# Patch products in six pieces, begun one image ahead and partly placed in the attention's tail

## The chip, the cores and the metric

One of the cores of a Trainium2 chip runs the whole program. The metric is the device time of that core in microseconds: 19424.55 us, the median of three runs of the kernel before (19423.96 to 19429.6). A lower time is better.

## The reference, cut to what matters

Sixty-four images of 3 x 224 x 224 go through one block of a vision transformer. Each image is cut into 196 patches of 768 numbers; a linear layer makes 192 numbers of each; two learned rows stand ahead of them, so an image is a sequence of 198 tokens.

```python
hidden = einsum('npd,hd->nph', patches, W_lin) + b_lin       # 196 x 768 times 768 x 192
h = concat([cls_tok, cls_token, hidden], axis=1)              # 198 x 192 for each image
h = h + attention(layernorm(h))                               # 12 heads of 16
h = h + expert_mlp(layernorm(h))                              # 16 experts, top 96 of 192 features
```

Attention is the usual one: query, key and value from the normalised tokens, scores, softmax over the keys, the weighted values, an output projection. The expert part sorts, for every token and each of 16 experts, 192 gate features, takes the best 96, gathers the token's features by them, and runs a small gated network on each. Everything is float32.

## The kernel before, in words

There are two stages, one after the other. The first, the image stage, runs once for each of the 64 images and stores the tokens `h` to memory. The second, the expert stage, runs over 99 tiles of 128 tokens. The change touches only the first. The rest of this section is about it.

An image's 198 tokens are handled as two halves (`j`) of 99. Each engine has its own list of instructions, written out by hand, with a loop over images (two images a turn on TensorE, VectorE and the DMA queue of SP, one on ScalarE and GpSimd); the engines meet by semaphores. No planner orders anything: what stands first in an engine's list runs first, and an instruction that waits holds up all that stand behind it on its engine.

Per image, TensorE (L444 to L578) does the following, in this order.

1. Turns the normalised tokens `a_x` (four transposes, L526) into bank 1; ScalarE copies them to `a_xT` (L846).
2. Query and key products of head groups 0 and 1 (`qk`, L466), into banks 2 and 3. VectorE biases and scales the queries (L1262), ScalarE the keys (L850).
3. Scores of group 0 (`scores`, L479: four heads in four banks 4 to 7, each head on its own 32 rows of the array). Then the query and key products of group 2 and the values (L539).
4. For each group, VectorE takes the minimum of the scores over the keys (`least`, L1268); TensorE turns these (`turn_max`, L489), VectorE subtracts them from the queries (`less_max`, L1273), TensorE makes the scores again with keys in the partitions (`scores_turned`, L504), ScalarE takes exps of them (L857), and TensorE multiplies them with the values (`pv`, L519). These steps of three groups are interleaved.
5. Between them stand the patch products of the next image (`patches`, L450 and L452): for each half, one product with the three learned rows (`sel` times `rows3`, L450) and six chunks of 128 of the 768 patch numbers (L452), all summed in bank 1. They stand in four groups of three chunks: after `scores(1)`, after `scores(2)`, after `scores_turned(0)`, after `scores_turned(1)`.
6. The tail. ScalarE copies the weighted values out of PSUM (`copy_pv`, L841); TensorE turns them back (six transposes, L562); VectorE divides by the softmax sum (L1297, L1298); TensorE turns the result `o_sb` (four transposes, L568); ScalarE copies it (L862); TensorE projects (eight loads, L576); VectorE adds the tokens and writes `hout` (L1305); SP stores it.

Each float32 product is shown in the trace as two weight loads and two matmuls, so that a chunk is two loads and a group of three chunks six; a transpose is one.

VectorE copies the next image's tokens out of bank 1 and takes their mean and variance (`hidden_stats`, L1246 to L1249) after the last `less_max`; GpSimd makes the reciprocal root (L1165, L1167); VectorE normalises (`hidden_norm`, L1254) after the division of L1298. So the next image's tokens are turned only when this image's projection has been issued.

The images lie in `space` in two buffers (`xin`, by parity). SP (`store_image`, L362) waits for an image's `hout`, stores it, and then loads the image two further on into the buffer that has come free (L356).

Of the kernel before, what the change touches and what calls it, by code (L numbers as in the profile page):

```python
# [28 lines left out]
IMAGES, SEQ, HALF = 64, 198, 99  # L29
D, DC = 192, 96  # L30
PATCH, PK = 768, 6
# [50 lines left out]
def build(nc, a, out):  # L82

    with ExitStack() as ctx:  # L84
# [6 lines left out]
        banks = [ctx.enter_context(nc.psum_tensor(f"bank{i}", [128, 512], F32)) for i in range(3)]  # L91
# [8 lines left out]
        ident = sb("ident", [128, 128])  # L100
# [65 lines left out]
        a_x = sb("a_x", [HALF, 2, D])  # L166
# [179 lines left out]
        def _(sp):  # L346
# [8 lines left out]
            def load_image(n, par):  # L355
                sp.dma_start(xin[:, par, :, :], xin_v[bass.ds(n, 1), :, :, :].rearrange(  # L356
                    "n p c s -> (n p) c s")).then_inc(s_xin[par], 16)
# [1 line left out]
            load_image(0, 0)  # L359
            load_image(1, 1)  # L360

            def store_image(n, par, last):  # L362
                after(sa_out, n + 1)
                sp.dma_start(h1[bass.ds(n * SEQ, SEQ), :].rearrange("(j p) d -> p j d", j=2),
                             hout[:, :, :]).then_inc(s_h1, 16)
                if not last:
                    load_image(n + 2, par)

            with sp.Fori(0, IMAGES // 2 - 1) as m:
                store_image(m * 2, 0, False)  # L370
                store_image(m * 2 + 1, 1, False)
            store_image(IMAGES - 2, 0, True)
            store_image(IMAGES - 1, 1, True)
            sp.wait_ge(s_h1, 16 * IMAGES)

            def load_tile(t):
# [48 lines left out]
        def _(pe):  # L425
# [15 lines left out]
            ins.then_inc(s_pt, 1)  # L441
            pe.wait_ge(s_gw, 1)

            def patches(par, k, j, chunks):  # L444

                if chunks[0] == 0 and j == 0:
                    pe.wait_ge(s_xin[par], (k + 1) * 16)
                o = banks[1][0:HALF, j * D:(j + 1) * D]
                if chunks[0] == 0:
                    mm(o, sel[:, j * HALF:(j + 1) * HALF], rows3[:, :], start=True, stop=False)  # L450
                for c in chunks:
                    ins = mm(o, xin[:, par, c, j * HALF:(j + 1) * HALF], w_patch[:, c, :],  # L452
                             start=False, stop=(c == PK - 1))
                if chunks[-1] == PK - 1 and j == 1:
                    ins.then_inc(sa_h, 1)

            def image(n, next_par=None, next_k=None):

                def next_patches(j, chunks):
                    if next_par is not None:  # L460
                        patches(next_par, next_k, j, chunks)

                def qk(g, bank):
                    for qk in range(2):
# [55 lines left out]
                                     start=(jk == 0), stop=(jk == 1), tile_position=(0, r))  # L520
                    ins.then_inc(sa_pv, 1)

                pe.wait_ge(sa_x, n * 2 + 2)
                for c in range(2):
                    for j in range(2):
                        ins = tr(banks[1][0:DC, (2 * c + j) * HALF:(2 * c + j + 1) * HALF],  # L526
                                 a_x[:, j, c * DC:(c + 1) * DC], ident[0:HALF, 0:HALF])
                ins.then_inc(sa_t, 1)
                pe.wait_ge(sa_xT, n + 1)
                qk(0, 2)  # L530
                qk(1, 3)
# [8 lines left out]
                                 start=(c == 0), stop=(c == 1))  # L540
                ins.then_inc(sa_v, 1)
                scores(1)
                next_patches(0, (0, 1, 2))
                pe.wait_ge(sa_va, n + 1)
                turn_max(0)
                scores(2)
                next_patches(0, (3, 4, 5))
                turn_max(1)
                scores_turned(0)
                next_patches(1, (0, 1, 2))  # L550
                turn_max(2)
                scores_turned(1)
                next_patches(1, (3, 4, 5))
                pv(0)
                scores_turned(2)
                pv(1)
                pv(2)

                pe.wait_ge(sa_oq, n * 2 + 2)
                for j in range(2):  # L560
                    for g in range(3):
                        ins = tr(banks[4 + j][0:HALF, g * 128:(g + 1) * 128],  # L562
                                 qT[:, g, j * HALF:(j + 1) * HALF], ident[:, :])
                    ins.then_inc(sa_ob, 1)
                pe.wait_ge(sa_o, n * 2 + 2)
                for c in range(2):
                    for j in range(2):
                        ins = tr(banks[2][0:DC, (2 * c + j) * HALF:(2 * c + j + 1) * HALF],  # L568
                                 o_sb[:, j, c * DC:(c + 1) * DC], ident[0:HALF, 0:HALF])
                ins.then_inc(sa_ot, 1)  # L570
                pe.wait_ge(sa_oT, n + 1)
                for j in range(2):
                    o = banks[0][0:HALF, j * D:(j + 1) * D]
# [3 lines left out]
                                 start=(c == 0), stop=(c == 1))  # L577
                ins.then_inc(sa_y, 1)  # L578

            patches(0, 0, 0, range(PK))  # L580
            patches(0, 0, 1, range(PK))
            with pe.Fori(0, IMAGES // 2 - 1) as m:
                image(m * 2, 1, m)
                image(m * 2 + 1, 0, m + 1)
            image(IMAGES - 2, 1, IMAGES // 2 - 1)
            image(IMAGES - 1)
            pe.wait_ge(sa_out, IMAGES)


# [241 lines left out]
        def _(act):  # L831
# [9 lines left out]
                af(qT[:, g:g + groups, :].rearrange("p g s -> p (g s)"), banks[2 + g // 2][:, 0:groups * SEQ],  # L841
                   ACT.Copy).then_inc(sa_oq, 1)

            def image(n):
                act.wait_ge(sa_t, n + 1)
                af(a_xT[0:DC, :, :].rearrange("p c s -> p (c s)"), banks[1][0:DC, 0:2 * SEQ],  # L846
                   ACT.Copy).then_inc(sa_xT, 1)
                for g in range(3):
                    act.wait_ge(sa_q, n * 3 + (g + 1))
                    af(kT[:, g, :], banks[(2, 3, 0)[g]][:, SEQ:2 * SEQ], ACT.Identity,  # L850
                       bias=b_qk[:, 1, g:g + 1]).then_inc(sa_k, 1)

                for h in range(HEADS):
                    act.wait_ge(sa_s2, n * HEADS + (h + 1))
                    if h == 8:
                        act.wait_ge(sa_pv, n * 3 + 1)
                    af(eT[:, h % 8, :, :].rearrange("p j s -> p (j s)"), banks[4 + h % 4][0:HALF, 0:2 * SEQ],  # L857
                       ACT.Exp, scale=-1.0).then_inc(sa_e, 1)
                copy_pv(n, 0, 2)
                copy_pv(n, 2, 1)  # L860
                act.wait_ge(sa_ot, n + 1)
                af(oT[0:DC, :, :].rearrange("p c s -> p (c s)"), banks[2][0:DC, 0:2 * SEQ],  # L862
                   ACT.Copy).then_inc(sa_oT, 1)

            with act.Fori(0, IMAGES) as n:
                image(n)


            def turned(no, dst, scale=1.0):
# [325 lines left out]
        def _(dve):  # L1195
# [61 lines left out]
            def image(n, par, more=True):  # L1257
# [33 lines left out]
                less_max(2)  # L1291
                if more:
                    hidden_stats(n + 1, 1 - par)
                for j in range(2):
                    dve.wait_ge(sa_ob, n * 2 + (j + 1))
                    ov = banks[4 + j][0:HALF, 0:HEADS * 32].rearrange("p (h w) -> p h w", w=32)
                    link(ve.reciprocal(rc[:, j, :].rearrange("p (h o) -> p h o", o=1), ov[:, :, HD:HD + 1]))  # L1297
                    ve.tensor_tensor(o_sb[:, j, :].rearrange("p (h d) -> p h d", d=HD), ov[:, :, 0:HD],  # L1298
                                     rc[:, j, :].rearrange("p (h o) -> p h o", o=1).broadcast_to(
                                         [HALF, HEADS, HD]), ALU.mult).then_inc(sa_o, 1)  # L1300
                if more:
                    hidden_norm(n + 1, 1 - par)
                dve.wait_ge(sa_y, n + 1)
                dve.wait_ge(s_h1, n * 16)
                ve.tensor_tensor(hout[:, :, :].rearrange("p j d -> p (j d)"), banks[0][0:HALF, 0:2 * D],  # L1305
# [164 lines left out]
```

## Time and profile before

| What | Value |
|---|---|
| median of three runs | 19424.55 us |
| profiled execution, its own time | 19436.06 us |
| its span (first to last instruction) | 19433.9 us |
| TensorE (PE) busy | 16330.1 us, 84% |
| VectorE (DVE) busy | 17842.7 us, 92% |
| ScalarE (ACT) busy | 14303.1 us, 74% |
| GpSimd (POOL) busy | 9643.0 us, 50% |
| mean granted clock of TensorE | 0.874 |

Busy shares are means over the whole span. PE is the matmuls, PEld the weight loads of TensorE, which overlap with them; SPq is the DMA queue of SP. The granted clock is 1.00 at 2.4 GHz and 0.50 at 1.2 GHz. In a timeline each row is a run of like instructions: start, length, engine, line of the kernel, operation, what is written and read, how many, and in brackets how long the engine was idle before and what ended that. "Issue" as the releaser means that the profile shows nothing that the engine waited for.

### The profile page before, as it was taken

The page shows a single profiled execution, that of the slowest core. Times are in us where ns is not written, and L with a number is a line of the kernel's source. Part 1 is how long each engine was busy: PE and PEld are TensorE (multiplying, and loading weights), DVE is VectorE, ACT ScalarE, POOL GpSimd, SP SyncE. Part 2 cuts the span into 40 slices and gives each one's busy share as a digit, 9 for nine tenths or more (in the row PEclk, how much of TensorE's full clock was granted, in tenths as well). Part 3 has the DMA queues.
Part 4 walks back from the last instruction along what each step waited for, and adds up shares of the span by engine and source line. Part 5 has one row for each costly group of instructions (what it writes and reads, how often), then busy time and mean ns, then how long its engine had stood idle before and what let it go on. Part 6 is the DMA issues. An engine that isn't in the chain of part 4 may idle for free. (4 is left out here: it accounts for less than half of the span.)

```text
span 19433.9 us, 547856 instructions
## 1 busy us (share of the span) xinstructions
PE 16330.1 (84%) x137424; PEld 8981.1 (46%) x137424; DVE 17842.7 (92%) x94498; ACT 14303.1 (74%) x35671; POOL 9643.0 (50%) x18053
## 2 busy tenths in 40 slices
PE   7888788888888888888888888888888888888888
PEld 6777444444444444444444444444444444444444
DVE  3444899999999999999999999999999999999998
ACT  2222677787777778778777777777777777777777
POOL 0000355555555555555555555555555555555555
PEclk8888888888888888888888888888888888888888
DMA  1000000000000000000000000000000000000000
GB/s 41 23 25 25 8 5 5 5 5 5 5 5 5 5 5 5 5 5 5 5 5 5 5 5 5 5 5 5 5 5 5 5 5 5 5 5 5 5 5 4
DMA packets 520432, 145.90 MB, mean 8 GB/s; under 512 B 439995, under 2 KB 507926, under 8 KB 516694
## 3 DMA queue, kind: packets, MB, share of 16 engines
q1 hardware_dynamic: 516886, 106.31, 2.9%
q8 instruction: 1287, 21.09, 0.5%
q14 instruction: 2259, 18.51, 0.3%
HBM read 76.98 MB, written 29.20 MB: 5 GB/s over the span
## 5 line engine op out<-in xcount | busy, mean ns | idle before, releaser
L912 ACT ACTIVATE space<-bank,hrow 128x384 f32<-128x384 f32 x12672 | 7112.0, 582 | 389.0 <-PE bank L624 306.9
L1353 DVE FIND_INDEX8 idx<-vals,left 128x8 uint16<-128x192 f32 x17424 | 5915.0, 352 | 0.0
L1350 DVE MAX8 vals<-left 128x8 f32<-128x192 f32 x17424 | 5311.6, 346 | 0.0
L624 PE MATMUL bank<-ab,spread 128*128 128x192 f16 x25344 | 4584.5, 271 | 857.9 <-ACT space L912 776.0
L1357 DVE MATCH_REPLACE8 left<-vals,left 128x192 f32<-128x192 f32 x15840 | 5304.7, 342 | 0.0
L1091 POOL TENSOR_TENSOR space<-space,mask 128x384 f32<-128x384 f32 x3168 | 2891.1, 913 | 2518.4 <-ACT space L918 2518.3
L624 PEld LDWEIGHTS bank<-ab,spread 128*128 128x128 f16 x25344 | 1984.9, 102 | 4282.2 <-ACT space L912 1821.5
L635 PE MATMUL zbank<-space,xbd 128*32 128x192 f32 x50688 | 3790.9, 375 | 0.5 <-ACT space L912 0.3
L908 ACT ACTIVATE mask<-bank,hrow 128x384 bf16<-128x384 f32 x3168 | 1848.8, 584 | 1906.1 <-PE bank L619 1903.8
L619 PE MATMUL bank<-low,spread_l 128*128 128x192 f16 x12672 | 1822.2, 274 | 1478.6 <-ACT low L899 1152.6
L619 PEld LDWEIGHTS bank<-low,spread_l 128*128 128x128 f16 x12672 | 1108.4, 105 | 2330.8 <-ACT space L912 1659.3
L1098 POOL TENSOR_TENSOR pw<-gg,wn 128x192 f32<-128x192 f32 x792 | 470.4, 594 | 2725.3 <-ACT gg L924 2725.3
L918 ACT ACTIVATE space<-zbank 128x384 f32<-128x384 f32 x3168 | 1550.5, 489 | 126.7 <-PE zbank L635 78.9
L661 PE MATMUL bank<-egu,gw 96*128 96x384 f32 x3168 | 1385.1, 519 | 293.3 <-ACT gw L928 292.5
L635 PEld LDWEIGHTS zbank<-space,xbd 128*32 128x32 f32 x50688 | 1053.5, 114 | 1180.9 <-issue 922.1
L666 PE MATMUL bank<-edn,hT 96*128 96x192 f32 x6336 | 1443.3, 350 | 0.9 <-ACT hT L871 0.9
L1353 DVE MATCH_VALUE_LOAD idx<-vals,left 128x8 f32 x17424 | 1258.1, 72 | 0.0
L1357 DVE MATCH_VALUE_LOAD left<-vals,left 128x8 f32 x15840 | 1207.9, 76 | 0.0
L1109 POOL TENSOR_TENSOR sg<-th,gu 128x192 f32<-128x192 f32 x1782 | 1055.9, 593 | 273.8 <-POOL th L1105 227.4
L1105 POOL TENSOR_SCALAR th<-th 128x192 f32<-128x192 f32 x1881 | 664.7, 353 | 1060.6 <-ACT th L934 765.5
L1112 POOL TENSOR_TENSOR hid<-sg,gu 128x192 f32<-128x192 f32 x1782 | 1059.0, 594 | 217.9 <-POOL sg L1109 153.8
L605 PE MATMUL bank<-gates,xT 97*128 97x384 f32 (+1 forms) x3168 | 1158.2, 487 | 1.9 <-ACT gs L876 1.3
(166 smaller groups left out, 23196.5 us busy)
## 6 DMA issues: line engine op xcount, KB each, us to landing
space<-in_x SPq DMA_DIRECT2D x64, 594.0 KB, 4.1
xbd<-xn_scratch SPq DMA_DIRECT2D x1584, 6.0 KB, 1.7
h_scratch<-hout SPq DMA_DIRECT2D x64, 148.5 KB
ht<-h_scratch SPq DMA_DIRECT2D x99, 96.0 KB, 1.9
xn_scratch<-xn SPq DMA_DIRECT2D x99, 96.0 KB, 1.6
hres<-h_scratch SPq DMA_DIRECT2D x99, 96.0 KB, 1.9
out<-ot SPq DMA_DIRECT2D x99, 96.0 KB, 1.6
edn<-in_ed_w SPq DMA_DIRECT2D x2, 1152.0 KB
```

The costliest lines, as they stand in the source:

```text
L619: ins = mm(o, spread_l[:, x, 2 * b + i, :], low[:, par, x, :, :].rearrange("p e k -> p (e k)"), start=(x == 0), stop=(x == 1))
L624: ins = mm(banks[1 + n % 2][:, i * D:(i + 1) * D], spread[:, g % HALFG, :], ab[:, par, g // HALFG, :, :].rearrange("p e k -> p (e k)"), st ...
L635: ins = mm(banks[3 + b % 2][32 * i:32 * i + 32, j * D:(j + 1) * D], xbd[:, 4 * c + i, :, :].rearrange("p t l -> p (t l)"), onehot[:, (2 * ...
L661: mm(banks[6][:, 0:2 * D], gw[:, e, :], egu[:, ex_, :], start=True, stop=True).then_inc(s_e, 1)
L666: ins = mm(banks[7][:, 0:D], hT[:, c, :], weights(c), start=(first and c == 0), stop=False, skip_group_check=True)
L908: af(mask[:, b, :], src, ACT.Relu, bias=hrow[:, 1:2]).then_inc(s_oh, 1)
L912: af(onehot[:, j, :], src, ACT.Relu, bias=hrow[:, 0:1]).then_inc(s_oh, 1)
L918: af(zc[:, b % 2, :], banks[3 + b % 2][:, 0:2 * D], ACT.Copy).then_inc(s_zc, 1)
L1091: pl.tensor_tensor(prod[:, b, :], zc[:, b % 2, :], mask[:, b, :], ALU.mult).then_inc(s_pk, 1)
L1350: ve.max(v[e], src[e]).then_inc(dch, 1)
L1353: ins = ve.max_index(idx[:, par, e, 8 * r:8 * r + 8], v[e], src[e])
L1357: ve.match_replace(left[:, e, :], v[e], src[e], LOW).then_inc(dch, 1)
```

## The change

The patch products of an image are cut into six pieces, one list for both halves: pieces 0, 1 and 2 are the chunks 0-1, 2-3 and 4-5 of the first half, pieces 3, 4 and 5 those of the second. Pieces 0 and 3 carry the product with the three rows.

In image n, pieces 3, 4 and 5 of image n+1 stand after `scores(1)`, after `scores_turned(0)` and after `scores_turned(1)`; the place after `scores(2)` is empty. Pieces 0, 1 and 2 of image n+2 stand in the tail: 0 after `pv(2)`, 1 after the transposes back, 2 after the transposes of `o_sb`. The transposes of the next image's normalised tokens (`turn_normed`) stand in the tail too, between the transposes back and piece 1, and write bank 7 and not bank 1. ScalarE copies them (`copy_normed`) before its copy of `oT`. VectorE's `hidden_norm` stands directly behind `hidden_stats`, ahead of the division. SP loads image n+2 as soon as the products of image n are done, ahead of the store of image n. The first image is prepared ahead of the loop, with pieces 0 to 2 of the second. The sorts of the expert stage are the same in both kernels: back to back, with the two experts of a pair interleaved.

```diff
-            def store_image(n, par, last):
+            def step_image(n, par, last):
+                if not last:
+                    after(sa_h, n + 1)
+                    load_image(n + 2, par)
                 after(sa_out, n + 1)
                 sp.dma_start(h1[bass.ds(n * SEQ, SEQ), :].rearrange("(j p) d -> p j d", j=2),
                              hout[:, :, :]).then_inc(s_h1, 16)
-                if not last:
-                    load_image(n + 2, par)
...
-            def patches(par, k, j, chunks):
-
-                if chunks[0] == 0 and j == 0:
+            PIECES = [(j, (c, c + 1)) for j in range(2) for c in range(0, PK, 2)]
+
+            def patches(n, par, k, piece):
+
+                j, chunks = PIECES[piece]
+                if piece == 0:
                     pe.wait_ge(s_xin[par], (k + 1) * 16)
+                    if not (isinstance(n, int) and n == 0):
+                        pe.wait_ge(sa_mv, n * 2)
                 o = banks[1][0:HALF, j * D:(j + 1) * D]
                 if chunks[0] == 0:
                     mm(o, sel[:, j * HALF:(j + 1) * HALF], rows3[:, :], start=True, stop=False)
                 for c in chunks:
                     ins = mm(o, xin[:, par, c, j * HALF:(j + 1) * HALF], w_patch[:, c, :],
                              start=False, stop=(c == PK - 1))
-                if chunks[-1] == PK - 1 and j == 1:
+                if piece == 5:
                     ins.then_inc(sa_h, 1)
 
-            def image(n, next_par=None, next_k=None):
-
-                def next_patches(j, chunks):
-                    if next_par is not None:
-                        patches(next_par, next_k, j, chunks)
+            def turn_normed(n):
+                pe.wait_ge(sa_x, n * 2 + 2)
+                for c in range(2):
+                    for j in range(2):
+                        ins = tr(banks[7][0:DC, (2 * c + j) * HALF:(2 * c + j + 1) * HALF],
+                                 a_x[:, j, c * DC:(c + 1) * DC], ident[0:HALF, 0:HALF])
+                ins.then_inc(sa_t, 1)
+
+            def image(n, par, k, left=2):
+
+
+                def next_patches(piece):
+                    if left:
+                        patches(n + 1, 1 - par, k + par, piece)
+
+                def second_patches(piece):
+                    if left > 1:
+                        patches(n + 2, par, k + 1, piece)
...
-                pe.wait_ge(sa_x, n * 2 + 2)
-                for c in range(2):
-                    for j in range(2):
-                        ins = tr(banks[1][0:DC, (2 * c + j) * HALF:(2 * c + j + 1) * HALF],
-                                 a_x[:, j, c * DC:(c + 1) * DC], ident[0:HALF, 0:HALF])
-                ins.then_inc(sa_t, 1)
                 pe.wait_ge(sa_xT, n + 1)
...
                 scores(1)
-                next_patches(0, (0, 1, 2))
+                next_patches(3)
                 pe.wait_ge(sa_va, n + 1)
                 turn_max(0)
                 scores(2)
-                next_patches(0, (3, 4, 5))
                 turn_max(1)
                 scores_turned(0)
-                next_patches(1, (0, 1, 2))
+                next_patches(4)
                 turn_max(2)
                 scores_turned(1)
-                next_patches(1, (3, 4, 5))
+                next_patches(5)
                 pv(0)
                 scores_turned(2)
                 pv(1)
                 pv(2)
-
+                second_patches(0)
                 pe.wait_ge(sa_oq, n * 2 + 2)
...
                     ins.then_inc(sa_ob, 1)
+                if left:
+                    turn_normed(n + 1)
+                second_patches(1)
                 pe.wait_ge(sa_o, n * 2 + 2)
...
                 ins.then_inc(sa_ot, 1)
+                second_patches(2)
                 pe.wait_ge(sa_oT, n + 1)
...
+            for piece in range(6):
+                patches(0, 0, 0, piece)
+            for piece in range(3):
+                patches(1, 1, 0, piece)
+            turn_normed(0)
             with pe.Fori(0, IMAGES // 2 - 1) as m:
-                image(m * 2, 1, m)
-                image(m * 2 + 1, 0, m + 1)
-            image(IMAGES - 2, 1, IMAGES // 2 - 1)
-            image(IMAGES - 1)
+                image(m * 2, 0, m)
+                image(m * 2 + 1, 1, m)
+            image(IMAGES - 2, 0, IMAGES // 2 - 1, 1)
+            image(IMAGES - 1, 1, IMAGES // 2 - 1, 0)
...
                 copy_pv(n, 0, 2)
                 copy_pv(n, 2, 1)
+                if more:
+                    copy_normed(n + 1)
                 act.wait_ge(sa_ot, n + 1)
...
                 if more:
                     hidden_stats(n + 1, 1 - par)
+                    hidden_norm(n + 1, 1 - par)
                 for j in range(2):
                     dve.wait_ge(sa_ob, n * 2 + (j + 1))
...
-                if more:
-                    hidden_norm(n + 1, 1 - par)
                 dve.wait_ge(sa_y, n + 1)
```

## Rows read from the trace of the kernel before

**Rows 1.** Windows: busy time of each engine, granted clock, DMA share, by stage.

```profile
core 0: us, PE busy (x) PEld busy (x) DVE busy (x) ACT busy (x) POOL busy (x), PEclk, DMA share, GB/s
200.00:1900.00 1700.00, 1507.22 (x12802) 1193.28 (x12804) 682.76 (x1708) 442.68 (x1048) 51.20 (x110) 0.83 0.08 25
2200.00:3000.00 800.00, 670.37 (x5680) 348.31 (x5673) 788.16 (x4282) 636.95 (x1593) 441.99 (x828) 0.89 0.03 5
```

**Rows 2.** Timeline of VectorE: the last instruction of two consecutive images.

```profile
1002.82 0.56 DVE L1305 TENSOR_TENSOR hout<-bank,h_sb 99x384 f32<-99x384 f32 x1 [3.97 <-PE bank L576]
...
1033.54 0.56 DVE L1305 TENSOR_TENSOR hout<-bank,h_sb 99x384 f32<-99x384 f32 x1 [3.97 <-PE bank L576]
```

**Rows 3.** Windows: a stretch at the lower granted clock.

```profile
1028.20:1038.44 10.24, 8.22 (x27) 7.24 (x28) 2.31 (x7) 1.27 (x3) 0.00 (x0) 0.50 0.24 74
```

**Rows 4.** Timeline of the tail of an image.

```profile
1025.89 0.50 PEld L519 LDWEIGHTS zbank<-space,vaug 99*32 99x32 f32 x16 [1.32 <-ACT space L857]
...
1027.22 0.36 PEld L562 LDWEIGHTS zbank<-ident,qT 128*99 128x99 f32 x3 [0.84 <-ACT qT L841]
...
1027.83 0.23 DVE L1297 RECIPROCAL rc<-zbank 99x12 f32<-99x12 f32 x1 [3.69 <-PE zbank L562]
...
1028.90 0.66 DVE L1254 TENSOR_SCALAR a_x<-h_sb,a_mv,a_rs 99x192 f32<-99x192 f32 x2
1029.04 0.56 PEld L568 LDWEIGHTS bank<-ident,o_sb 99*96 99x96 f32 x4 [1.13 <-DVE o_sb L1298]
...
1029.98 0.50 ACT L862 ACTIVATE oT<-bank 96x396 f32<-96x396 f32 x1 [2.81 <-PE bank L568]
...
1030.52 2.33 PEld L576 LDWEIGHTS bank<-w_o,oT 97*99 97x99 f32 x8 [0.92 <-ACT oT L862]
...
1032.88 0.85 PEld L526 LDWEIGHTS bank<-ident,a_x 99*96 99x96 f32 x4
```

**Rows 5.** Timeline of the head of an image.

```profile
1003.38 0.50 ACT L846 ACTIVATE a_xT<-bank 96x396 f32<-96x396 f32 x1 [3.63 <-PE bank L526]
...
1003.93 2.48 PEld L466 LDWEIGHTS bank<-a_xT,w_qk 96*128 96x128 f32 x8 [0.92 <-ACT a_xT L846]
...
1008.67 0.16 PEld L479 LDWEIGHTS zbank<-kT,qT 32*99 32x99 f32 x1 [0.23 <-issue]
...
1009.53 1.31 PEld L466 LDWEIGHTS bank<-a_xT,w_qk 96*128 96x128 f32 x8 [0.26 <-issue]
```

**Rows 6.** Timeline of the middle of the same image.

```profile
1012.96 0.33 PEld L450 LDWEIGHTS bank<-rows,sel 3*99 3x99 f32 x2
1013.54 0.90 PEld L452 LDWEIGHTS bank<-w_patch,space 128*99 128x99 f32 x6 [0.25 <-issue]
...
1018.07 0.16 PEld L504 LDWEIGHTS bank<-qT,kT 32*99 32x99 f32 x1 [0.23 <-DVE mx L1268]
...
1019.09 1.28 ACT L857 ACTIVATE space<-bank 99x396 f32<-99x396 f32 x3
...
1020.22 0.16 PEld L504 LDWEIGHTS zbank<-qT,kT 32*99 32x99 f32 x1
...
1021.26 0.90 PEld L452 LDWEIGHTS bank<-w_patch,space 128*99 128x99 f32 x6 [0.26 <-issue]
1022.41 0.49 PEld L519 LDWEIGHTS bank<-space,vaug 99*32 99x32 f32 x16 [0.25 <-issue]
1023.22 0.16 PEld L504 LDWEIGHTS zbank<-qT,kT 32*99 32x99 f32 x1 [0.32 <-issue]
```

**Rows 7.** Windows: the last image from its middle on, and the first from its middle on.

```profile
2031.72:2052.20 20.48, 15.96 (x112) 9.73 (x110) 2.42 (x8) 6.25 (x15) 0.00 (x0) 0.50 0.03 8
92.95:103.19 10.24, 8.99 (x119) 6.25 (x117) 3.32 (x10) 5.66 (x14) 0.94 (x2) 1.00 0.01 2
```

**Rows 8.** Timeline of TensorE's loads: the first image, then the last.

```profile
87.94 1.69 PEld L452 LDWEIGHTS bank<-w_patch,space 128*99 128x99 f32 x6 [0.48 <-issue]
...
2031.83 0.23 PEld L504 LDWEIGHTS bank<-qT,kT 32*99 32x99 f32 x1 [0.23 <-DVE mx L1268]
...
2043.03 0.62 PEld L562 LDWEIGHTS zbank<-ident,qT 128*99 128x99 f32 x3 [1.14 <-ACT qT L841]
```

**Rows 9.** DMA issues, from the page: size and median time to landing, us.

```profile
space<-in_x SPq DMA_DIRECT2D x64, 594.0 KB, 4.1
```

More of the change, by code:

```diff
@@ L365, in store_image @@
                              hout[:, :, :]).then_inc(s_h1, 16)
-                if not last:
-                    load_image(n + 2, par)
             with sp.Fori(0, IMAGES // 2 - 1) as m:
[L370 to L373, printed above, removed]
+                step_image(m * 2, 0, False)
+                step_image(m * 2 + 1, 1, False)
+            step_image(IMAGES - 2, 0, True)
+            step_image(IMAGES - 1, 1, True)
             sp.wait_ge(s_h1, 16 * IMAGES)
@@ L578, in image @@
                 ins.then_inc(sa_y, 1)
-            patches(0, 0, 0, range(PK))
-            patches(0, 0, 1, range(PK))
+            for piece in range(6):
[3 more added lines that the diff above has]
+            turn_normed(0)
             with pe.Fori(0, IMAGES // 2 - 1) as m:
-                image(m * 2, 1, m)
-                image(m * 2 + 1, 0, m + 1)
-            image(IMAGES - 2, 1, IMAGES // 2 - 1)
-            image(IMAGES - 1)
+                image(m * 2, 0, m)
+                image(m * 2 + 1, 1, m)
+            image(IMAGES - 2, 0, IMAGES // 2 - 1, 1)
+            image(IMAGES - 1, 1, IMAGES // 2 - 1, 0)
             pe.wait_ge(sa_out, IMAGES)
@@ L842, in copy_pv, with copy_normed, image @@
                    ACT.Copy).then_inc(sa_oq, 1)
-            def image(n):
+            def copy_normed(n):
                 act.wait_ge(sa_t, n + 1)
-                af(a_xT[0:DC, :, :].rearrange("p c s -> p (c s)"), banks[1][0:DC, 0:2 * SEQ],
+                af(a_xT[0:DC, :, :].rearrange("p c s -> p (c s)"), banks[7][0:DC, 0:2 * SEQ],
                    ACT.Copy).then_inc(sa_xT, 1)
+            def image(n, more=True):
                 for g in range(3):
@@ L863, in image @@
                    ACT.Copy).then_inc(sa_oT, 1)
-            with act.Fori(0, IMAGES) as n:
+            copy_normed(0)
+            with act.Fori(0, IMAGES - 1) as n:
                 image(n)
+            image(IMAGES - 1, False)
             def turned(no, dst, scale=1.0):
```

## The prediction, made before the changed kernel ran

> **What bounds the kernel now.** I read the page first: over the whole span VectorE is the busiest engine. But the share is an average over two stages, so I asked for the busy time by stretches. The reader is to see two different kernels: in the image stage VectorE works 683 of 1700 us and TensorE 1507, at a mean clock of 0.83; in the expert stage VectorE works 788 of 800 us [rows 1]. The change touches the image stage only. In the expert stage VectorE is full, and what TensorE does there is unchanged, so I put no gain and no loss on it.
>
> Next the length of one image: the timeline of VectorE's last instruction of an image, the sum into `hout`, comes at 1002.82 and again at 1033.54, a period of 30.72 us [rows 2]. Sixty-four of them are some 1966 us, a tenth of the run. All savings are a few us of this period times about 62.
>
> Third, the granted clock, since a mean of 0.83 must hide two levels. In one period it is at 0.50 (1.2 GHz) for 10.24 us, from 1028.20 to 1038.44 [rows 3]; the mean of 0.83 then leaves 1.00 (2.4 GHz) for the other 20.48 us: (20.48 + 5.12) / 30.72 = 0.83. The fall comes in the attention's tail, where TensorE does small groups of transposes and waits for ScalarE and VectorE in between; the rise comes after the output projection and the first query/key products, which run back to back.
>
> Last, the timeline of the tail and of the next image's head [rows 4, 5] gives the chain that sets the period: pv(2), ScalarE's copy, six transposes back (1027.22), VectorE's division, transposes of o (1029.04), ScalarE's copy (1029.98), output projection (1030.52), transposes of the normed tokens (1032.88), ScalarE's copy, query/key products (1034.65, that is 1003.93 one period on), first scores (1008.67).
>
> **The change part by part.** I write positions as times of the image shown; "high" and "low" are the clock. All costs are times between the starts of TensorE's weight loads, which set its pace.
>
> Patch products between the score steps. Before there are four groups: two with the three-row product and three chunks, two of three chunks. Six chunk loads take 0.90 at high, so a chunk is 0.30 and a piece of two chunks 0.57 (the first load overlaps) [rows 6]. Pieces 3, 4 and 5 remain here. The group after scores(2) vanishes (0.90, and 0.26 of issue ahead of it). It gives nothing: the first pass of the next scores still waits for VectorE's minimum at 1018.07 [rows 6], and VectorE has no less to do. Bounds 0 and 1.16; I take 0, the row that shows the wait. The first group, one chunk shorter, is covered by the same minima: 0 as well. The third group loses a chunk too; behind it the turned scores need four exps, the last ending at 1019.09 + 1.28 = 1020.37, against their start at 1020.22 [rows 6]; covered, 0. The fourth group (1021.26) stands straight before pv(0) (1022.41) and the last scores (1023.22) [rows 6]; the exps before these end earlier. One chunk less is -0.33, and everything behind moves up by it.
>
> Piece 0 stands between pv(2) and the transposes back. After a pv step the next loads start 0.81 later (1022.41 to 1023.22) [rows 6]; then the three-row product 0.33, 0.25 of issue, and two chunks 0.57 [rows 6]: 1.96 after pv(2)'s start. Before, the transposes back came 1027.22 - 1025.89 = 1.33 after it [rows 4]. So +0.63. It also waits for the mean and variance of image n+1; VectorE has these before it goes idle for 3.69 us [rows 4], so that wait is over; were it not, transposes, copy and projection of this image would all stand behind it.
>
> The normed tokens' transposes and piece 1 stand between the transposes back and those of o. Before, TensorE used 0.69 of the 1.82 us between their starts and then waited 1.13 for VectorE [rows 4]. Now it has 0.69 + 0.56 + 0.57 = 1.82 of work (four such transposes load in 0.56 at high, by the row of o's). Exactly filled: 0; at low it would be 0.88 times as much again (below), 1.6. Bounds 0 and 1.6. VectorE's normalisation (0.66) moves ahead of its division, into the idle 3.69 us [rows 4]: 0. ScalarE's copy for the next image (0.50) falls between its pv copy and its o copy, where it idled 2.81 us [rows 4]: 0. Should that cover go, the projection is late by the 0.50. Piece 2 (0.57) lies in the 0.92 us in which TensorE waited for ScalarE before the projection [rows 4]: 0.
>
> The projection then is followed at once by the query/key products. Before, from the end of its loads at 1032.85 to 1034.65 there were the token transposes (0.85) and the wait for ScalarE: 1.80 [rows 4, 5]. All of that goes: -1.80.
>
> The clock. In the tail TensorE now has no wait longer than a few tenths, where it had 1.1 and 0.9. If it keeps the high clock, the projection's eight loads take the 1.31 of eight query/key loads at high instead of 2.33: -1.02. The two query/key groups until scores(0) take 1.31 + 1.31 + 0.23 = 2.85 instead of 1008.67 - 1003.93 = 4.74: -1.89 [rows 4, 5]. VectorE's query and ScalarE's key copy fit beside the second group.
>
> Sum at high throughout: -0.33 + 0.63 - 1.80 - 1.02 - 1.89 = -4.41, a period of 26.3.
>
> Against it stands the middle of the image. From piece 3 to piece 4 there are now only scores and max transposes, some 5 us paced by VectorE. The last image before shows this: it has no patch products, and its clock was low from 2031.72 on, among the scores and far ahead of the tail [rows 7]. So I expect the clock to fall there, or in the pv steps (TensorE waits 1.32 before pv(2)) [rows 4], in most images. But the low stretch should be short: in image 0 the six chunk loads of the first group ran low (1.69), and the clock was back at high from 92.95, in the midst of scores and chunks [rows 7, 8]. The price of a short one goes by that row: low loads take 1.69 / 0.90 = 1.88 times as long. Among pieces 4 and 5 that is +0.5 for a piece and +0.9 for a score step (1020.22 to 1021.26), less the 0.5 that the exps hide (0.15 to 1020.37, and the lost chunk's 0.33), so 0.9; in the tail the 1.6 above; nothing in an image that escapes. I take 1.0, nearest to the first. Bounds 0 and 2.5 (one of each). Net -3.4, period 27.3.
>
> The Trainium skill (TensorE: Matmul & The Clock Gate, section "A second HAM failure mode: psum-queue depth-cycling") speaks against this change: small idles between groups of matmuls are enough to make the clock swing, and the re-warming costs throughput, although no single wait is long. By that rule, emptying the score steps costs what filling the tail gives, and the time would be near that of rival (c); the last image agrees that the clock falls there, and no run yet shows for how long.
>
> SP's queue. The image load now waits for the patch products of its buffer and is issued one image ahead, right behind the previous store, as before. It lands 4.1 us after issue and is wanted some 20 us later [rows 9]: 0. The new wait is long fulfilled; behind it in the queue is only the store. GpSimd keeps its work: 0.
>
> Ends. Three more pieces ahead of image 0, about 2 us minus what VectorE's statistics hide: +1. Image 62 has no pieces in its tail and saves the hand-over, about 2. Images 0 to 61: 62 x 3.4 = 211. Together -212. The profiled execution took 19436 (span 19433.9, 2 around it), so 19224; the median run is 11.5 shorter, so 19212.
>
> **The rivals.** (a) High throughout: 62 x 4.4 = 273, 19150. For it: every large wait of the tail is filled. Against it: the last image.
> (b) Two low stretches an image, or a long one: period up to 28.9, 62 x 1.8 = 112, 19312; up to 29.8, 19370. For it: nothing shows how fast short pieces bring the clock back.
> (c) The tail still runs low as before. Then -0.33 + 0.63 + 1.6 + 0.4 (the transposes of o, 0.85 at low, and piece 2, 1.07, against the 1.48 to the projection) - 1.80 = +0.5: 62 x 0.5 = +31, 19456, no change. Against it: it needs low through work without gaps, and such work ended the low stretch in every image.
> (d) Slower: the clock falls in the score steps and stays low to the end of the tail. In the last image from 2031.83, the scores at the same place as 1018.07, to the transposes back at 2043.03 [rows 8] are 11.2 us, against 9.15; with pieces 4 and 5 low (1.07 each) and piece 0 low (1.15 x 1.88 = 2.2) it is 15.5, against my 9.15 + 0.30 = 9.45: +6.1, and 1.6 in the tail. Minus 4.4 it is +3.3, 62 x 3.3 = 205, 19629. It decides from the point where the low clock costs more than 4.4 an image. For it: the last image did stay low. Against it: it had no chunks.
> (e) The projection and the query/key products run low as before, but the tail's pieces still fit: -0.33 + 0.63 - 1.80 = -1.5, 62 x 1.5 = 93, 19331; it counts with (b).
>
> **How the numbers follow.** Forecast (period 26.9 to 27.9) 0.52; (a) 0.14; (b) with (e) 0.25; (c) 0.04; (d), or a part of it, 0.05. 0.2% is 39 us, about what a measurement can tell from no change. Faster takes the forecast, (a) and all but a thin part of (b): 0.91; same 0.04; slower 0.05. The range goes from (a), 19150, to a period of 29.1, 19325, and leaves out the far part of (b), (c) and (d), somewhat under 0.2. (Within the forecast the time is 19187 to 19250: 62 x 3.8 = 236 and 62 x 2.8 = 174, and the 1 at the ends.)
>
> **What would show it.** The interval between `hout` sums falls from 30.72 to about 27.3. The projection's eight loads take 1.3, not 2.3, and the query/key loads begin at once behind them. The transposes back start about 2.0 after pv(2), and TensorE's wait before the transposes of o is gone. The mean clock of the stage is over 0.9, with low stretches among pieces 4 and 5 or around pv(2). Wrong would be: the projection still at 2.3; VectorE waiting longer at the division; a stage clock under 0.85; a change of more than 15 us in the expert stage.

## The result, and the profile after

The changed kernel took 19205.25 us, the median of four runs (19203.39 to 19208.01), against 19427.07 (four runs of the kernel before, 19423.96 to 19437.68): a ratio of 0.988, 95% interval 0.9868 to 0.9892, 222 us faster. Forecast were 19212 and -212. The time, the direction and the mean period of an image (27.33 us measured, 27.3 forecast) came out. Several terms of the sum did not, and two of them cancelled; that the total is so close is partly luck.

The windows of the changed kernel, to be held against [rows 1] and [rows 3]. The columns are the same. The first row is the image stage, the second the expert stage. Then come one whole image at the high clock; the low stretch within an image whose clock fell among the score steps; and that of one whose clock fell in the tail.

```profile
200.00:1700.00 1500.00, 1447.29 (x12759) 1099.93 (x12758) 686.86 (x1705) 441.25 (x1045) 51.17 (x110) 0.94 0.09 28
2200.00:3000.00 800.00, 668.15 (x5678) 350.37 (x5671) 785.83 (x4269) 639.05 (x1601) 445.12 (x834) 0.89 0.03 5
870.91:896.86 25.95, 24.99 (x234) 19.05 (x233) 12.46 (x31) 8.02 (x19) 0.93 (x2) 1.00 0.09 29
826.60:833.44 6.84, 6.84 (x42) 4.57 (x44) 0.76 (x4) 3.23 (x8) 0.00 (x0) 0.50 0.00 0
864.15:867.57 3.42, 3.42 (x16) 3.29 (x16) 1.15 (x4) 0.00 (x0) 0.00 (x0) 0.50 0.00 0
```

The mean clock of the image stage rose from 0.83 to 0.94. VectorE in the expert stage is as full as before. The stage after the last `hout` takes 17375 us against 17384; over all profiles of this case it lies between 17375 and 17397 with the same instructions, so those 9 us are no effect of the change. The image stage ends at 1828.4 instead of 2049.7.

The images are not alike any more. Of 60 intervals between the sums into `hout`, 23 are 25.95 to 25.97 us and have no low stretch, 15 are 27.5 with one of 3.4 us from the chunks of piece 0 on, and 22 are 28.5 to 28.6 with one of 6.8 us from the turned scores of group 0 to the first loads of pv(0). Their mean is 27.3. In the kernel before nearly all were 30.72 [rows 2].

TensorE's loads in the tail of the image at high, for [rows 4], and one row of the next head, for [rows 5]:

```profile
890.28 0.49 PEld L538 LDWEIGHTS zbank<-space,vaug 99*32 99x32 f32 x16 [1.32 <-ACT space L878]
891.09 0.24 PEld L456 LDWEIGHTS bank<-rows,sel 3*99 3x99 f32 x2 [0.32 <-issue]
891.58 0.57 PEld L458 LDWEIGHTS bank<-w_patch,space 128*99 128x99 f32 x4 [0.25 <-issue]
892.15 0.44 PEld L574 LDWEIGHTS zbank<-ident,qT 128*99 128x99 f32 x3
...
892.86 0.41 PEld L467 LDWEIGHTS bank<-ident,a_x 99*96 99x96 f32 x4
893.23 0.58 PEld L458 LDWEIGHTS bank<-w_patch,space 128*99 128x99 f32 x4
894.04 0.34 PEld L583 LDWEIGHTS bank<-ident,o_sb 99*96 99x96 f32 x4 [0.24 <-DVE o_sb L1324]
894.35 0.58 PEld L458 LDWEIGHTS bank<-w_patch,space 128*99 128x99 f32 x4
895.18 1.23 PEld L592 LDWEIGHTS bank<-w_o,oT 97*99 97x99 f32 x8 [0.25 <-ACT oT L885]
896.41 1.36 PEld L485 LDWEIGHTS bank<-a_xT,w_qk 96*128 96x128 f32 x8
...
899.35 0.17 PEld L498 LDWEIGHTS bank<-kT,qT 32*99 32x99 f32 x3
```

The reader sees the tail as it was meant: piece 0 (891.09 to 892.15) ahead of the transposes back, the tokens' transposes and piece 1 where TensorE used to wait, piece 2 before the projection, the projection in 1.23 us, and the query/key loads directly at its end. The next view has the loads of piece 4 and of pv(0) in the middle of an image whose clock fell there, then the same two in the image at high. It shows what pays for the gain: a two-chunk piece takes 1.05 instead of 0.57 (piece 5, at 831.79, does so too), and from piece 4 to pv(0) it is 4.98 instead of 3.17.

```profile
828.34 1.05 PEld L458 LDWEIGHTS bank<-w_patch,space 128*99 128x99 f32 x4 [0.50 <-issue]
...
833.32 0.52 PEld L538 LDWEIGHTS bank<-space,vaug 99*32 99x32 f32 x16 [0.48 <-ACT space L878]
...
883.62 0.57 PEld L458 LDWEIGHTS bank<-w_patch,space 128*99 128x99 f32 x4 [0.26 <-issue]
...
886.79 0.49 PEld L538 LDWEIGHTS bank<-space,vaug 99*32 99x32 f32 x16 [0.25 <-ACT space L878]
```

Up to the fall both images run alike. Counted from their sums into `hout` (814.90 and 870.91), the 93 loads of TensorE and the instructions of VectorE and ScalarE before 826.5 start within 0.01 us of their like in the other image. So nothing in the image itself tells which images fall; what decides it stays open.

### The profile page after: what moved, and what is told of

It reads as the page before. It is cut to its first block and busy times, and to the rows that moved or that the text cites. A ratio compares the mean times of both kernels' runs of the same rounds, so it can differ in the third digit from the quotient of the medians.

```text
span 19203.4 us, 547995 instructions
## 1 busy us (share of the span) xinstructions
PE 16228.8 (85%) x137424; PEld 8867.5 (46%) x137424; DVE 17847.6 (93%) x94498; ACT 14304.2 (74%) x35671; POOL 9642.2 (50%) x18053
```

## The experiments

My theory after the result: the change has three parts that must be priced apart. The hand-over (tokens turned in the tail), the pieces in the tail, and the clock, which by my theory is high or low by where TensorE's work lies. The rivals were that the hand-over alone carries the gain, and that the longer images have another cause than the clock. Every kernel was timed in three rounds beside the kernel before on the same chip (19434 in the first four, 19433 in the next three, 19430 in the last two). The changed kernel was timed only in its own set, where the kernel before took 19427, so differences of a few us between it and an experiment mean nothing; there the period decides. Each row of the table gives the median, the ratio to the kernel before with its 95% interval, and the mean of 58 intervals between the sums into `hout` in the middle of the image stage.

| Run | us | ratio | mean period |
|---|---|---|---|
| changed kernel | 19205 | 0.988 (0.9868 to 0.9892) | 27.33 |
| e1_fill | 19152 | 0.9853 (0.9837 to 0.987) | 26.09 |
| e2_order | 19229 | 0.9891 (0.9875 to 0.9908) | 27.54 |
| e3_tail | 19314 | 0.9934 (0.9917 to 0.995) | 29.01 |
| e4_shift | 19096 | 0.9822 (0.9805 to 0.9838) | 25.60 |
| e5_early0 | 19094 | 0.9826 (0.981 to 0.9843) | 25.52 |
| e6_no45 | 19429 | 0.9999 (0.999 to 1.0009) | 30.72 |
| e7_spare | 19190 | 0.9872 (0.9855 to 0.9888) | 26.87 |
| e8_hidden | 19061 | 0.9801 (0.9783 to 0.9819) | 24.90 |
| e9_order_spare | 19111 | 0.9827 (0.9811 to 0.9845) | 25.66 |

### Is it the clock? Spare products among the score steps

```diff
 scores(2)
+if left:
+    for c in range(4):
+        mm(banks[0][0:HALF, 2 * SEQ:512], xin[:, 1 - par, c, 0:HALF],
+           w_patch[:, c, 0:512 - 2 * SEQ], start=True, stop=True)
 turn_max(1)
```

> The changed kernel with four spare products (98 us of columns thrown away: 99 rows of patches against 116 columns, into unused columns of bank 0) in the place after scores(2) that the change left empty. No other instruction differs. Theory A (the clock sets what is left over): with that place filled the clock no longer falls among the score steps; images of 25.96 and some of 27.5 us stay, those of 28.5 vanish; mean period 26.0 to 26.9 instead of 27.33, so 30 to 80 us faster than the changed kernel, 19125 to 19175. Theory B (the longer images come from something else than the clock in the score steps, and more work only costs): 19205 or up to 60 us more.

(The "98 us" in it is a slip of the pen and stands for nothing.) Measured: 55 of 60 intervals at 25.95 to 25.96, none at 28.5, five at 27.5, and 53 us less than the changed kernel. More work, less time. The clock's fall among the score steps was the cause of the 28.5 us images; theory B is out.

### The hand-over alone

```diff
-PIECES = [(j, (c, c + 1)) for j in range(2) for c in range(0, PK, 2)]
+PIECES = [(j, (c, c + 1, c + 2)) for j in range(2) for c in range(0, PK, 3)]
...
 # the four groups of image n+1 stand after scores(1), scores(2),
 # scores_turned(0), scores_turned(1); none stands in the tail
```

> Only the hand-over is changed: the next image's tokens are normalised and turned in the tail, into bank 7, as in the changed kernel, but the patch products stay in four groups of the next image between the score steps, as before; nothing is begun one image ahead. Theory A (hand-over and filling are separate gains, and without pieces in the tail the clock still falls there): the 1.8 us of the hand-over go, the projection still runs low (2.33), period about 28.9, 19425 - 62 x 1.8 = 19313. Theory B (the hand-over is nearly all of the gain, and the clock follows by itself because projection and query/key products now run back to back): 19240 or less.

Theory A said 19313; the run took 19229. So the hand-over alone brings 205 us where the whole change brought 222, and theory B's figure is right here. The timeline of TensorE's loads shows the two kinds of tail: two projections, one image apart, each with the query/key loads right behind it.

```profile
932.24 1.23 PEld L590 LDWEIGHTS bank<-w_o,oT 97*99 97x99 f32 x8 [0.79 <-ACT oT L881]
933.47 1.36 PEld L485 LDWEIGHTS bank<-a_xT,w_qk 96*128 96x128 f32 x8
...
957.90 2.32 PEld L590 LDWEIGHTS bank<-w_o,oT 97*99 97x99 f32 x8 [0.79 <-ACT oT L881]
960.26 2.64 PEld L485 LDWEIGHTS bank<-a_xT,w_qk 96*128 96x128 f32 x8
```

Without any piece in it, most often every other tail stays high (1.23), and the tails that fall low are low for 6.8 us and not for 10.24 [rows 3], but for four in 60 intervals, which are low for 13.7 and stretch the interval to 30.87. From projection to projection the high image takes 957.90 - 932.24 = 25.66 us. That is shorter than the changed kernel's 25.95. The pieces in the tail cost 0.3 an image and give it back only through the clock.

### The pieces alone

```diff
+turn_normed(n)                       # at the head of image n
 pe.wait_ge(sa_xT, n + 1)
...
-if left:
-    turn_normed(n + 1)               # in the tail
...
-    hidden_norm(n + 1, 1 - par)      # ahead of the division
+if more:
+    hidden_norm(n + 1, 1 - par)      # behind it
```

> Only the pieces are changed: six pieces, three of them in the tail one image ahead, as in the changed kernel, but the tokens are normalised after the division and turned and copied at the head of the next image, as before. Theory A: the tail stays high, so the projection takes 1.2 and the query/key groups 2.9; the hand-over comes back at 1.3 to 1.8; period 27.3 to 29.1 with the price of the low stretches, about 28.7, 19300. Theory B (the pieces in the tail are worth nothing by themselves, the clock falls in the hand-over's wait): projection or query/key loads low, 30 us a period or more, 19380 or more.

Measured: 19314, theory A's figure to 0.1%. The projection ran at 1.23 and the two query/key groups at high, but every image fell low among the score steps: 30 intervals of 28.2 with a low stretch of 3.4 us, 30 of 29.8 with one of 6.8. Alone, the hand-over gives 3.2 a period, the pieces 1.7, both together 3.4. They do not add. My reading is that both gain by the same low stretches, which are shorter or fewer in each.

### The same pieces in other places

```diff
 scores(2)
+next_patches(4)
 turn_max(1)
 scores_turned(0)
-next_patches(4)
+next_patches(5)
 turn_max(2)
 scores_turned(1)
-next_patches(5)
 pv(0)
```

> The changed kernel with piece 4 after scores(2) and piece 5 after scores_turned(0); nothing after scores_turned(1). No work is added. Theory A: no place of the score steps is without patch products for long, so the clock does not fall there; the fall between pv(1) and pv(2) stays. The last scores may start up to 0.5 us earlier. Mean period 25.6 to 26.9, 19090 to 19175. Theory B (place of the pieces in the middle does not matter, only the tail's): 19190 to 19215.

Measured: 57 of 60 intervals at 25.52, three at 27.1, and 109 us less than the changed kernel with exactly its instructions. Theory A holds. Of the 1.73 by which the mean period is shorter, 1.3 are the low stretches that are gone and 0.43 (25.95 - 25.52) is the place of piece 5, which had stood ahead of pv(0) and the last scores.

```diff
 pv(1)
+second_patches(0)
 pv(2)
-second_patches(0)
```

> The shifted arrangement (piece 4 after scores(2), piece 5 after scores_turned(0)) with piece 0 moved from behind pv(2) to between pv(1) and pv(2), where TensorE waits about 1.0 us for ScalarE's exps. No work is added. Theory A (piece 0 is on the path behind pv(2), and it also keeps the clock from falling in the pv steps): every image at high, 24.9 to 25.1 us against 25.52, no image at 27; 19050 to 19070. Theory B (piece 0 behind pv(2) was hidden, ScalarE's copy being late anyway): 25.5, 19085 to 19105.

Measured, against e4_shift: every interval at 25.52, none at 27, and the same time within its spread. Half of theory A: the clock never fell. But the piece saved nothing on the path. In its new place it begins 0.81 after pv(1) and is longer than TensorE's wait there, so that pv(2) itself comes 2.1 us after pv(1) and not 1.5. It had only changed sides.

### How bad can a fall get? Fewer products

```diff
 scores_turned(0)
-next_patches(4)
 turn_max(2)
 scores_turned(1)
-next_patches(5)
 pv(0)
```

> The changed kernel without pieces 4 and 5: four of the six chunks of the second half are left out of the sum, so two products of two chunks less stand between the score steps. It asks how long the clock stays low when nothing but score steps and pv follow. Theory A (rival d of the prediction: without chunks the low clock lasts until the tail's pieces): images with a low stretch of 10 us or more, 4 us or more above the shortest image; mean period 28 or more although work was removed, 19250 or more. Theory B (score steps alone bring the clock back): low stretches no longer than 6.8 us, mean period 26.9 or less, 19180 or less.

Measured: 19429, as slow as the kernel before, with a third of an image's chunks left out, so that its result is wrong. The window of one low stretch, from the turned scores of group 0 to the transposes of o:

```profile
951.75:968.82 17.07, 16.81 (x118) 11.28 (x118) 4.36 (x14) 6.23 (x15) 0.93 (x2) 0.50 0.00 0
```

Its images are 30.4 to 31.1 us, with low stretches of 13.7 or 17.1 us. Theory A. That its mean period is the 30.72 of the kernel before to a hundredth follows from no sum made here and stays open. This is rival (d) of the prediction, and it was two pieces away.

### The clock alone

The kernel before, nothing moved, with two spare chunks in each of three waits:

```diff
+def spare():
+    for c in range(2):
+        mm(banks[0][0:HALF, 0:D], w_patch[:, c, 0:HALF], w_patch[:, c, :], start=True, stop=True)
...
 pv(1)
+spare()
 pv(2)
...
+spare()
 pe.wait_ge(sa_o, n * 2 + 2)
...
+spare()
 pe.wait_ge(sa_oT, n + 1)
```

> The kernel before, nothing moved, with spare products of two chunks (weights times weights into bank 0, thrown away) in three places where TensorE waits: between pv(1) and pv(2), after the transposes back, after the transposes of o. Theory A (the filling works through the clock alone): the tail and the next head run high, projection 1.2 for 2.3, query/key groups 3.0 for 4.7, token transposes 0.5 for 0.85: period about 27.5 without any hand-over change, 19425 - 63 x 3.2 = 19225. Theory B (the order of the hand-over decides, filling gives at most what it gave beside it, 0.4 an image): 19400 or more.

Measured: 19190, a period of 26.87 in every image, against 27.33 in the changed kernel. Two sums into `hout`, one image apart, and the window of the stage:

```profile
884.61 0.56 DVE L1312 TENSOR_TENSOR hout<-bank,h_sb 99x384 f32<-99x384 f32 x1 [2.29 <-PE bank L583]
911.47 0.56 DVE L1312 TENSOR_TENSOR hout<-bank,h_sb 99x384 f32<-99x384 f32 x1 [2.29 <-PE bank L583]
```

```profile
200.00:1700.00 1500.00, 1420.44 (x13621) 1111.04 (x13620) 690.34 (x1729) 448.18 (x1064) 51.96 (x112) 1.00 0.09 28
```

The spare products cost nothing on the path: the loads of pv(2) start 1.81 after those of pv(1) (1.82 before) and those of the transposes of o 1.82 after the transposes back (1.82 before). So of the 4.76 us by which a high image of the changed kernel is shorter than one before, 3.85 (30.72 - 26.87) can be had from the clock alone, and nothing had to be moved for it.

### A version that keeps all of it

Chunks only where VectorE or ScalarE sets the pace, none behind pv(2), none after `scores_turned(1)`, and one spare chunk between pv(1) and pv(2):

```diff
+PIECES = [((0, 0), (0, 1)), ((0, 2), (0, 3)), ((0, -1), (0, 4), (0, 5), (1, 0)),
+          ((1, 1), (1, 2), (1, 3)), ((1, -1), (1, 4), (1, 5))]      # (half, chunk), -1: three rows
...
 scores(1)
-next_patches(3)
+next_patches(2)
...
 scores(2)
+next_patches(3)
 turn_max(1)
...
-next_patches(5)
 pv(0)
 scores_turned(2)
 pv(1)
+mm(banks[0][0:HALF, 0:D], w_patch[:, 0, 0:HALF], w_patch[:, 0, :], start=True, stop=True)
 pv(2)
-second_patches(0)
...
-second_patches(1)
+second_patches(0)
...
-second_patches(2)
+second_patches(1)
```

> All chunks in places where the other engines set the pace, none behind pv(2) and none after scores_turned(1): chunks 0-1 and 2-3 of the first half in the tail (the places of pieces 1 and 2), then the three-row product, 4-5 and the second half's 0 after scores(1), 1-3 after scores(2), the other three-row product and 4-5 after scores_turned(0). Between pv(1) and pv(2) one spare chunk (thrown away, into bank 0) that fits in TensorE's wait there. Theory A (with the clock at high throughout, piece 0's place is what is left of the path): 25.52 less 0.56 to 0.63, 24.9 to 25.0 us in every image; 19434 - 63 x 5.75 = 19070, less 10 for a better first image, 19055 to 19070. Theory B (the tail is set by ScalarE or VectorE once the clock is high): 25.3 to 25.5, 19080 to 19100.

Measured: 19061, every interval 24.90 or 24.91, 144 us less than the changed kernel. Against the 25.52 of e4_shift that is 0.62, of which 0.55 is the place of piece 0 (from pv(2) to the transposes back 1.33 against 1.88) and 0.07 the way from there to the transposes of o (1.82 against 1.89): the first two losses in the table of the next section.

And the hand-over alone (the kernel of e2_order) with the spare chunks of e7_spare:

```diff
-PIECES = [(j, (c, c + 1)) for j in range(2) for c in range(0, PK, 2)]
+PIECES = [(j, (c, c + 1, c + 2)) for j in range(2) for c in range(0, PK, 3)]
...
 pv(1)
+spare()
 pv(2)
...
+spare()
 pe.wait_ge(sa_o, n * 2 + 2)
...
+spare()
 pe.wait_ge(sa_oT, n + 1)
```

> The hand-over alone in the tail (patch products in four groups between the score steps, as before) with the three spare products of the run before in the pv steps and the tail. Theory A (hand-over and filling are separate once the clock is high): every image high, 25.66 us (the high images of the hand-over alone), 19433 - 63 x 5.06 = 19115. Theory B (the spare products in the tail delay the transposes of o beside the tokens' transposes): 26.0 or more, 19135 or more.

Measured: 19111, every interval 25.66 to 25.67, theory A to 5 us. With the clock held high the periods come out as the rows of the traces say they should (25.66 here, 24.9 in e8_hidden): 26.87 for the old order, 25.66 with the hand-over, 25.95 with the pieces of the change, 25.52 with these shifted, 24.90 with none of them on the path.

## Why the prediction was right or wrong, point by point

The terms at high, each as the prediction has it against the high image shown above. The period was 4.76 shorter, not 4.41.

| Step | forecast | measured | from |
|---|---|---|---|
| fourth group one chunk shorter | -0.33 | -0.33 | scores(1) to last scores: 10.84 before, 10.51 after |
| piece 0 behind pv(2) | +0.63 | +0.54 | 892.15 - 890.28 = 1.87 against 1.33 |
| tokens' transposes and piece 1 | 0 | +0.07 | 894.04 - 892.15 = 1.89 against 1.82 |
| transposes of o to projection | 0 | -0.34 | 895.18 - 894.04 = 1.14 against 1.48 |
| projection's loads | -1.02 | -1.10 | 1.23 against 2.33 |
| hand-over | -1.80 | -1.80 | query/key loads at the projection's end |
| query/key groups to scores | -1.89 | -1.80 | 899.35 - 896.41 = 2.94 against 4.74 |

The structure was right: which waits go, that the vanished group and the one-chunk cuts at VectorE's minima give nothing, that piece 0 costs and the two others hide. One term was misread. The prediction took the 0.56 of the four transposes of o [rows 4] for loads at high. That row begins at 1029.04, and [rows 3] shows the clock low from 1028.20. In the last image of the changed kernel, whose clock is low, they take 0.57; at high they take 0.34, and with the matmuls behind them the projection comes 0.34 sooner. The prediction had both rows and did not lay one on the other. The same 0.56 stood for the tokens' transposes, which take 0.41 at high, so that the place of piece 1 was not exactly filled: TensorE still waits 0.24 there, for VectorE.

The term that was most wrong is the price of a low stretch. Forecast was 0.9 among pieces 4 and 5 and 1.6 in the tail, 1.0 for the mean image. Measured: 28.5 - 25.95 = 2.6 among the score steps, 27.5 - 25.95 = 1.5 in the tail, nothing in 23 images of 60, so 1.4 in the mean. For the score steps I priced one piece and one score step, less 0.5 for the exps. The low stretch of 6.8 us in fact covers the second half of the turned scores of group 0, two pieces, the max transposes and a score step. From the turned scores of group 0 to piece 4 it is 2.99 (828.34 - 825.35) against 2.27 (883.62 - 881.35), 0.72 more, and from piece 4 to pv(0) 4.98 against 3.17, 1.81 more; nothing of it was hidden.

The tail's 1.6 came near the 1.5 by luck. It was the price of the tokens' transposes and piece 1. In the tail whose clock fell at 864.15 they cost 0.95 more than at high (865.14 to 867.98, 2.84 against 1.89), and piece 0, which that price left out, 0.48 more (862.79 to 865.14, 2.35 against 1.87).

The two errors, 0.35 too little gain and 0.4 too small a price, cancel, and that is why the period came out at the forecast 27.3. With only the gain put right the sum would have given 26.95, with only the price 27.7, both within the forecast's 26.9 to 27.9, so the range was sound and the last figure was luck.

That the clock would fall among the score steps was argued from the last image of before, and the spare products of e1_fill showed it. That it would be back soon rested on image 0, and held, with less room than the prediction gave it. It put 0.05 on rival (d), the clock low from the score steps to the tail. e6_no45 shows it in every image when two pieces are missing. There the period is that of before, so the low clock ate all that the change gains at high, which is 4.76 an image and what the missing pieces save besides; the prediction's break-even was 4.4.

The attribution was too neat. The prediction booked 1.80 for the hand-over and 2.91 for a clock that the tail's pieces keep high. But the hand-over alone already shortens or removes the low stretch and gets 3.2; that it does so by setting projection and query/key products back to back is argued, not shown. The spare products alone get 3.85. At high the hand-over is worth 26.87 - 25.66 = 1.21, not 1.80, since the token transposes and the wait of [rows 4, 5] were themselves partly a low-clock price: in e7_spare, at high, they take 1.25 (884.15 to 885.40). The sum was right as a sum and wrong as a split.

The Trainium skill (TensorE: Matmul & The Clock Gate, section "A second HAM failure mode: psum-queue depth-cycling") tells of a kernel whose clock swings through frequent small idles of TensorE between groups of matmuls. The trace agrees in so far as the clock fell here in the score steps with no long wait: from 814 to 833.4 no wait of TensorE's loads was over 0.5 us. That small idles were the cause is not shown, for by the matmuls' modelled ends TensorE was busy for 11.68 of the 11.70 us before the fall (814.90 to 826.60). The same page of the Trainium skill, section "HAM oscillation — how this bites in real kernels", looks for the fall at long waits; this fall came without one.

SP's earlier load, the new wait on the mean and variance, VectorE's and ScalarE's moved instructions cost nothing, as forecast. The ends gave more than the 1 us booked: the first sum comes 2.9 us earlier although the first patch product starts 3.8 later (in image 0 the clock is low for 6.8 us and not for 20.5 any more), and the last two intervals are 6.2 shorter. With 58 intervals by 3.4 (197) and some 15 in the first two and the third from the end, the image stage is 221 us shorter; the rest to 230 of the profiled spans is the expert stage's own spread.

## What to carry to other kernels

When a profile shows TensorE at two clocks within a loop, price every instruction at the clock of its own row, and test first what the clock alone is worth: spare products in the waits, with nothing moved, gave here as much (244 us) as the change they were to explain (222), or a little more. When work is moved to fill one gap, look at the gap that it leaves: the same instructions in other places of the same loop took 19205 or 19096 us. Gains that came through the clock did not add here (3.2 and 1.7 alone, 3.4 together); once it was held high, the periods could be forecast from rows to 0.1 us.

## What the runs showed of the hardware that was not expected

- Leaving out a third of the patch chunks cost 224 us against the changed kernel (e6_no45), and adding products saved 53 (e1_fill) and 244 (e7_spare, against the kernel before).
- A loop with fixed work can settle in a pattern over several images: 25.96, 28.5, 25.96, 28.57, 27.5 and so on in the changed kernel, 28.23 and 29.80 in turn in e3_tail.
- After a fall among the score steps the clock was low for 6.8 us with two pieces behind it and for up to 17.1 us with none, although by the matmuls' modelled ends TensorE was busy for 16.81 of 17.07 us there. A busy share near 1 in that view does not say that the clock will rise.
